# The second expert product takes both halves of a round in turn, and its result is laid out by expert

**Trace summary.** The page is one execution under the profiler, slowest core; times in us unless marked ns, Lnnn a source line. Parts: engine busy times, 40 slices in busy tenths (PEclk is TensorE's granted clock), DMA queues, the critical chain, the costliest instruction groups (busy, mean ns, idle before and its releaser), DMA issues.

```text
span 265.7 us, 7637 instructions
## 1 busy us (share of the span) xinstructions
PE 242.1 (91%) x3145; PEld 206.6 (78%) x3145; DVE 181.9 (68%) x403; ACT 128.5 (48%) x243; POOL 78.3 (29%) x97
## 2 busy tenths in 40 slices
PE   2899859999999999999999999999866888989995
PEld 2899549998887899888799888878545677986662
DVE  4656713687947867966788777896897455766764
ACT  2553640445554454636435555578563433663331
POOL 8702014113520031450113387355496000000000
PEclk9999997999999999999999999999999999999999
DMA  6904975941034942005900713933999800001222
GB/s 179 356 10 129 263 147 144 214 144 65 2 79 129 195 156 81 4 19 139 159 3 2 273 47 89 191 43 70 188 194 192 305 7 5 2 2 62 83 95 82
DMA packets 35961, 30.23 MB, mean 114 GB/s; under 512 B 21288, under 2 KB 31832, under 8 KB 35928
## 3 DMA queue, kind: packets, MB, share of 16 engines
q1 hardware_dynamic: 35160, 29.72, 46.2%
q10 hardware_dynamic: 768, 0.04, 0.2%
HBM read 23.34 MB, written 4.35 MB: 104 GB/s over the span
## 4 chain that ended last, share of the span: by engine, by line
PE 72%; DVE 9%; SPq 7%; DMA 7%; issue 3%; POOL 1%; ACT 1%; ACTq 0%
PE bank L380 22%; PE bank L370 18%; PE bank L693 6%; PE bank L467 5%; PE bank L449 4%; SPq L308 4%; PE bank L725 3%; DMA bias_tab<-tab_scratch 3%; PE bank L674 3%; DMA p_bias<-L_attn_proj_b 2%; PE bank L499 2%; DVE xn L1007 2%; PE bank L619 2%; PE bank L481 2%; PE bank L504 1%
## 5 line engine op out<-in xcount | busy, mean ns | idle before, releaser
L1352 POOL TENSOR_TENSOR score<-score,row_max 128x512 f32<-128x512 f32 x16 | 16.8, 1052 | 61.7 <-DVE row_max L1036 61.7
L982 DVE TENSOR_TENSOR xT_low<-bank,xT_high 128x512 fp32r<-128x512 f32 x32 | 20.6, 686 | 14.9 <-ACT xT_high L770 14.8
L770 ACT CAST xT_high<-bank 128x512 fp32r<-128x512 f32 x32 | 17.4, 594 | 21.0 <-PE bank L370 21.0
L923 ACT COPY dispT<-bank 128x512 f32<-128x512 f32 x30 | 16.0, 598 | 7.7 <-PE bank L620 7.5
L791 ACT COPY h<-bank 128x256 f32<-128x256 f32 x16 | 6.0, 374 | 25.2 <-DVE stat L992 25.2
L370 PE MATMUL bank<-ident,x_sb 128*128 128x128 f32 x128 | 17.1, 276 | 0.1
L1025 DVE TENSOR_TENSOR v_sb<-bank,v_bias 128x256 f32<-128x256 f32 x16 | 6.4, 422 | 15.3 <-PE bank L380 8.2
L1302 DVE COPY mixed<-bank 128x512 f32<-128x512 f32 x16 | 11.1, 692 | 8.5 <-PE bank L370 8.5
L766 ACT COPY mixed<-bank 128x512 f32<-128x512 f32 x16 | 9.4, 586 | 15.4 <-PE bank L370 15.4
L693 PE MATMUL bank<-inner_bd,f_sb 64*128 64x128 f32 x256 | 15.4, 275 | 1.2 <-issue 1.2
L370 PE MATMUL bank<-ident,interT_a 128*128 128x128 f32 x64 | 15.6, 285 | 0.9 <-DVE interT_b L745 0.9
(11 more groups left out here) (155 smaller groups left out, 643.5 us busy)
## 6 DMA issues: line engine op xcount, KB each, us to landing
x_sb<-x SPq DMA_DIRECT2D x16, 512.0 KB, 5.4
f_sb<-L_ffn_f SPq DMA_DIRECT2D x16, 256.0 KB, 10.3
v_bd<-v_scratch SPq DMA_DIRECT2D x16, 136.0 KB, 4.4
k_bd<-kT SPq DMA_DIRECT2D x16, 128.0 KB, 2.6
v_scratch<-v_sb SPq DMA_DIRECT2D x8, 256.0 KB, 2.2
f_early<-L_ffn_f SPq DMA_DIRECT2D x4, 512.0 KB, 5.3
f_late<-L_ffn_f SPq DMA_DIRECT2D x4, 512.0 KB, 6.1
out<-y_sb SPq DMA_DIRECT2D x16, 128.0 KB, 1.7
```

The lines of the kernel that those rows point to most:

```text
L770: nc.scalar.copy(dst, bank[i][:, :]).then_inc(high_done[i] if done is None else done, 1)
L923: nc.scalar.copy(dispT[:, half, :, 4 * t:4 * t + 4], bank[k].rearrange("p (c e) -> p e c", c=4)).then_inc(copied[k], 1)
L982: nc.vector.tensor_tensor(dst, bank[i][:, :], high_part.bitcast(F32), ALU.subtract).then_inc(copied[i], 1)
L1352: nc.gpsimd.tensor_tensor(rows, rows, row_max[:, t, :].unsqueeze(2).broadcast_to([P, 16, KEYS]), ALU.subtract).then_inc(shifted, 1)
```

**Timings so far.**

- time, median of 3: 265.86 us (265.62 to 267.26)
- profiled execution: 267.47 us
- its span: 265.7 us
- mean granted clock of TensorE: 0.992
- TensorE matmul busy: 242.1 us (91%)
- TensorE weight load busy (overlaps): 206.6 us (78%)
- VectorE busy: 181.9 us (68%)
- ScalarE busy: 128.5 us (48%)
- GpSimd busy: 78.3 us (29%)

**Computes.**

```python
logits = einsum('bgtd,des->bgtes', grouped, controller) + tie
perm = (logits == max(logits, over the 32 tokens t))
dispatched = einsum('bgtd,bgtes->bgesd', grouped, perm)
inner = relu(einsum('bgesd,desf->bgesf', dispatched, f1) + bias)   # f: 32
intermediate = einsum('bgesf,esfd->bgesd', inner, f2)              # d: 256
out = einsum('bgesd,bgtes->bgtd', intermediate, perm)
```

**Modification.** It acts at two places. The second product takes both halves of a round one after the other, followed by the next `expand`, instead of all four rounds of half 0 (mixed with the expansions) and then all of half 1; the batches n and the places of the bias and relu steps among the copies are renumbered to fit. And `interT` is stored with the expert outside and the group inside: the copies write a contiguous run of 8 experts x 64 groups and read the bank straight, where before they read it with a step and wrote runs of 8; the transposes load their 128 columns (experts) with a step of 64 elements (256 bytes) where they were contiguous.

```diff
@@ -165,13 +165,13 @@
         dispT = place("dispT", 2, EXPERTS, NG)
         assert at[0] <= v_bd_from
         at[0] = dispT_from
-        interT_b = place("interT_b", NG, EXPERTS)
+        interT_b = place("interT_b", EXPERTS, NG)
         at[0] = v_bd_from
         f2_sb = place("f2_sb", SLOTS, C)
         assert at[0] <= v_bd_end
         f1_late = place("f1_late", 2, 2, GROUP, FF)
         innerT = place("innerT", SLOTS, NG)
-        interT = (place("interT_a", NG, EXPERTS), interT_b)
+        interT = (place("interT_a", EXPERTS, NG), interT_b)
         at[0] = x_cur_from
         mixed = place("mixed", 2, 4, C)
         y_sb = place("y_sb", 4, C)
@@ -684,7 +684,7 @@
                     pe.wait_ge(inner_even, rnd + 1)
                     pe.wait_ge(inner_odd, rnd + 1)
                 for m in (2 * rnd, 2 * rnd + 1):
-                    n = 8 * half + m
+                    n = 4 * rnd + 2 * half + m % 2
                     for s in PAIR_BANKS[n % 3]:
                         room(s, MIX0[s] + n // 3)
                     for q in range(4 * m, 4 * m + 4):
@@ -698,19 +698,16 @@
 
             expand(0)
             expand(1)
-            contract(0, 0)
-            expand(2)
-            contract(0, 1)
-            expand(3)
-            contract(0, 2)
-            contract(0, 3)
             for rnd in range(4):
+                contract(0, rnd)
                 contract(1, rnd)
+                if rnd < 2:
+                    expand(rnd + 2)
 
             def turn_mixed(t):
                 for a in range(2):
                     i = 4 * (t % 2) + a
-                    turn4(i, COMB0[i] + t // 2, [interT[half][:, 4 * t + c, :] for c in (2 * a, 2 * a + 1) for half in range(2)])
+                    turn4(i, COMB0[i] + t // 2, [interT[half][:, :, 4 * t + c] for c in (2 * a, 2 * a + 1) for half in range(2)])
 
             for s in range(8):
                 pe.wait_ge(copied[s], COMB0[s])
@@ -741,8 +738,8 @@
         def take_contracted(eng, copy, n, jp):
             s = PAIR_BANKS[n % 3][jp]
             eng.wait_ge(filled[s], MIX0[s] + n // 3 + 1)
-            first = 16 * (n % 8) + 8 * jp
-            copy(interT[n // 8][:, :, first:first + 8], bank[s].rearrange("p (e g) -> p g e", e=8)).then_inc(copied[s], 1)
+            first = 32 * (n // 4) + 16 * (n % 2) + 8 * jp
+            copy(interT[n // 2 % 2][:, first:first + 8, :], bank[s].rearrange("p (e g) -> p e g", e=8)).then_inc(copied[s], 1)
 
         def batch_of(tensor, b):
             return tensor[:, bass.ds(4 * b, 4), :]
@@ -965,8 +962,8 @@
             odd_experts(1)
             for n in range(16):
                 take_contracted(act, nc.scalar.copy, n, 0)
-                if n in (1, 3):
-                    odd_experts(n // 2 + 2)
+                if n in (3, 7):
+                    odd_experts(n // 4 + 2)
             with act.Fori(0, NT // 2) as i2:
                 for s in range(2):
 
@@ -1292,8 +1289,8 @@
             even_experts(1)
             for n in range(16):
                 take_contracted(dve, nc.vector.tensor_copy, n, 1)
-                if n in (1, 3):
-                    even_experts(n // 2 + 2)
+                if n in (3, 7):
+                    even_experts(n // 4 + 2)
 
             def take_turned(s, job):
                 k = s % 2
```

**Outcome.** Change in run time: +1.7%.

| | before | after |
|---|---|---|
| time, median of 4 | 265.74 us (264.9 to 267.26) | 270.87 us (269.2 to 273.21) |
| ratio | | 1.0171, 95% interval 1.0106 to 1.0236 |
| profiled execution, and its span | 267.47 us, 265.7 us | 272.19 us, 270.4 us |
| TensorE matmul busy | 242.1 us | 248.3 us |
| TensorE weight load busy | 206.6 us | 213.4 us |

The account below looks back on a forecast made before the run. TensorE was taken to bound the last quarter of the span; 265.86 us less 0.4 for the new order plus 0.1 for starts of tiles gave 265.6 us, range 264.3 to 275.0.

Parts of the forecast that it names:

- Which engine bounds the stage: Last quarter of the span: TensorE is the bound, with contraction, expansion, the last copy and the turns in its chain.
- The copies: Copies into interT: straight runs gain nothing, 692 ns on VectorE as before; the last still ends the stage with 0.70 us.
- The order: Second product interleaved with expansions: products' time stays; 0.4 us of the idle 1.23 us on TensorE counted on as gain.
- The stepped load: Turns' weight load, step 64 elements: twice the time per column adds 44 ns, should hide behind the turn before.
- The starts of tiles: Where each tile's turns begin: perhaps 0.1 us added by the stepped weight load.
- The strongest way to slower: Turns' load several times slower per column or not overlapping: 121 ns more each, 281.4 us; half, 273.6; slower over 1%: 0.38.
- no cost: Turns' weight load with the step: taken as likeliest to add no time, apart from perhaps 0.1 us at starts of tiles.

**Why the prediction was wrong.**

The main cause of the slowdown is the stepped weight load of the turns: with 128 columns that lie 256 bytes apart, it no longer fits under the turn before it. The 128 turns took 21.82 us instead of 16.28, which is 5.54 us more; the turns began 0.7 us earlier in the new order. With the layout changed alone and the order left as it was, eight turns took the same 1.37 us, and the kernel took 271.62 us beside 267.36 us of the kernel before, the ratio 1.0171 of the full change. With the step kept and the load cut to 64 columns, which leaves out half of the experts, eight turns took 1.03 us again, as before the change.

**Which engine bounds the stage: right.** TensorE was said to bound the last quarter of the span, and what its turns lost went straight into the time: 5.54 us lost and 0.73 won leave 4.8, and the two traces differ by 4.7.

**The copies: right.** A straight run was said to copy no faster than runs of eight; for 128x512 elements VectorE took 692 ns in both, ScalarE 586 before and 587 after.

**The order: right in kind, too small.** 0.4 us of the idle time of 1.23 us was counted on, without a mechanism; 0.69 us of it went (1.23 to 0.54), and the turns started 0.73 us earlier. That it went at all was in part luck: seven traces in the old order have 0.96 to 1.55 us of idle time at this place, the one trace of the new order 0.54, and what it waits for is not shown.

**The stepped load: this step failed.** It was argued that a column costs about 0.34 ns, that a load of twice the time per column adds 44 ns, and that this should hide behind the turn before. The 0.34 ns came from two rows of different forms, the load of a transpose with 128 columns (140 ns) and that of an f32 product with 32 (107 ns); no run checks it. The first loads of a tile, which no turn overlaps, give the cost with the step: 0.22 us with 128 columns and 0.15 with 64, so about 1.1 ns a column and, as an estimate, some 140 ns for all 128. That is three times the 0.34 ns, where twice had been allowed: the load grew by 80 ns (0.14 to 0.22 us) and not by 44. And it did not hide. The turns had been put at 121 ns each, which is the mean with the start of the first one in it; the loads really followed one another every 109 ns. Some 140 ns of columns don't fit into that, and the distance of the turns rose to 147 ns: 38 of the 80 ns showed in each turn that follows another, 4.3 us in all.

**The starts of tiles: too small.** 0.1 us was added for them. The load that opens a piece of turns has no turn to hide behind, and grew by the full 0.08 us; fifteen such pieces make 1.2 us.

**The strongest way to slower: the right mechanism, too large a price.** It named a stepped load several times slower per column, at 121 ns more for each turn and 281.4 us, with half of that at 273.6 us as equally possible. It came true with 43 ns more for each turn in the mean, at 270.87 us, below both, because the turn before still hid about half of what the load had grown by (42 of 80 ns). The range of 264.3 to 275.0 us took it in, but it was not taken as the likeliest case: "no cost" rested on no row of a stepped load, and the 265.6 us and the chance of 0.58 for a change within 1% rested on that.

The Trainium skill bears on both halves of the failed step. Its page "TensorE: Matmul & The Clock Gate", section "Back-to-back issue gap", says that in a stream of loads and matmuls the distance of the matmuls is set by both. The traces agree: the stream is the same in all three, and the turns are 109 ns apart with the load of 140 ns, 147 with that of 256, and 109 with the half load of 151. The Trainium skill, page "Advanced Engine Details and Errata", section "Memory Cachelines", states 16-byte lines in SBUF and a penalty when each access goes to another line, with two hits on a line enough to absorb it. A penalty at one hit a line is borne out: steps of 16, 64, 256 and 260 bytes took eight turns from 1.02 to 1.16, 1.10, 1.37 and 1.21 us. But these four differ, and a step of 8 bytes, with two hits a line, already took 1.16 us, so two hits were not enough here. The measurement decides.

**What to carry to other kernels.**

When a layout can put a step either into a copy or into the weights that TensorE loads, leave it in the copy: in this kernel the copy of 128x512 took 692 ns with and without it, while the load with a step of 64 elements cost the 128 turns on the critical chain 43 ns more each in the mean. If the step can't be avoided, try a shorter one: steps of 2, 4 and 16 elements gave back 3.4 to 4.4 of the 5.5 us of the turns. Or pad it: 65 elements for 64 gave back 2.7. Each of these is read from the trace of one run. And judge whether a longer load hides by the distance between turns, against a load that no turn overlaps, not by the length of records that overlap.

**What the runs showed of the hardware that had not been expected.**

The cost of a stepped f32 weight load of 128 columns depends on the step, and not in order of its size. The load record is that of the transposes of `interT_a`:

| step, elements (bytes) | eight turns | median load record | all 128 turns |
|---|---|---|---|
| 1 (4) | 1.02 us | 140 ns | 16.28 us |
| 2 (8) | 1.16 us | 209 ns | 18.40 us |
| 4 (16) | 1.16 us | 209 ns | 18.40 us |
| 16 (64) | 1.10 us | 196 ns | 17.45 us |
| 64 (256) | 1.37 us | 256 ns | 21.82 us |
| 65 (260) | 1.21 us | 217 ns | 19.12 us |
| 64 (256), 64 columns only | 1.03 us | 151 ns | 16.41 us |

(The last column is the piece of sixteen turns and the fourteen pieces of eight in the chain.) Which property of the addresses makes a step of 64 worse than 65 and one of 16 better than 2 stays open; no run isolates it.

The longer idle pieces called "issue", in which TensorE waits for nothing that the profile shows, stand at fixed places of its instruction stream in this stretch, while their length varies from run to run. Counted in matmul records, of which an f32 product has two: every kernel has a piece 55 records ahead of the first contraction. From it, the next came 55 + 32 + 128 + 32 + 128 + 4 = 379 records later before the change and 55 + 64 + 128 + 5 = 252 later after it; in the kernel with a step of 4 elements, one of 0.46 us came after 55 + 32 + 39 = 126, and one of 1.27 us 89 + 32 + 128 + 4 = 253 after that. These are about 3, 2, 1 and 2 times 126. The page of the profile before has 25 packets of 0.41 MB in all on the instruction queue, and TensorE has 3145 matmul records: 126 for each packet, if nearly all of them are TensorE's, which is an assumption. The Trainium skill, page "Runtime: NRT & Kernel Launch", section "Instruction fetch mechanics", says that instructions are fetched in blocks of 16 KiB while the current ones run, and that the cost of passing from one to the next is mostly hidden. These packets have that size. So the idle time may be a wait for the next block where quick instructions use one up, and then it is not hidden here. The 128 records of an expansion take 1.92 us and 64 of a contraction 3.77 us, so spacing the expansions apart leaves more time for a fetch. That fits the 0.69 us won by the new order, but no run took the fetch away, so it is a reading of positions and not shown.
